# Last phase of a two-layer graph kernel: finish steps over 2.5 rows, an accumulating transfer for the residual, eight split slots

### What does this kernel compute?

```python
# layer 0
x = _layernorm(x + (x @ W_self.T + (adj @ x) @ W_neigh.T + b), axis=-1)
# layer 1
A_t = adj + eye(n)
D_inv = where(A_t.sum(axis=1) > 0, A_t.sum(axis=1) ** -0.5, 0)
HW = x @ W.T + b
x = _layernorm(x + relu((D_inv[:, None] * A_t * D_inv[None, :]) @ HW), axis=-1)
```

### Which lines change?

- The finish steps of a row are placed later: relu 8 halves, statistics 11 and scale 18 halves after the row's end (before 6, 6 and 10), with tighter places for rows 13 and 14.
- DVE's residual add of rows 0 to 14 is gone. POOL issues a transfer that reads the layer-0 output from DRAM and adds it onto the relu result in SBUF; two buffers (`feat` and `h`) take turns. The 15 loads of `x1_back` into SBUF ahead of the last phase are gone.
- The split slots of the phase are eight: four in the freed part of `z_hi`, and the four before.
- In the first pair, the two halves of column 15 of row 0 come behind six tiles (12 halves) in place of four tiles, and the `EARLY` steps are spread wider. Row 1 accumulates in `ps_late[1]`.
- POOL stores a row's result after it has issued the next row's transfer, and does not wait for the store to land; ACT and DVE wait for it before they write `g_raw`.

The diff, cut to its core:

```diff
-    PAIRS = [(0, 1), (1, NB // 2)]
     BASE2 = base1(NS)
+    LAST_ROW = base1(NS - 1) + (SB - 1) * row_tiles(NS - 1)
+    PER_ROW = 2 * SB
+    PER_PAIR = 2 * PER_ROW
     USUAL = dict(add=2, turn=3, low=5, fetch=7, norm=7, scale=10, g=11, round=12, split=13)
-    EARLY = dict(add=0, turn=1, fetch=4, norm=4, low=5, g=6, scale=6, round=7, split=7)
-    FINISH = dict(add=1, turn=2, relu=6, residual=6, scale=10)
+    EARLY = dict(add=2, turn=1, fetch=5, norm=5, low=5, g=9, round=9, split=10, scale=13)
+    FINISH = dict(add=2, turn=3, relu=8, stats=11, scale=18)
+    FINISH_LAST = {NB - 3: dict(add=2, turn=3, relu=7, stats=9, scale=15),
+                   NB - 2: dict(add=1, turn=1, relu=5, stats=8, scale=9)}
+    FINISH_FROM = {0: PER_PAIR - 2, 1: PER_PAIR + 2}
     def pair_halves(first):
-        order = [(0, q) for q in range(2 * SB)] + [(1, q) for q in range(2 * SB)]
+        order = [(0, q) for q in range(PER_ROW)] + [(1, q) for q in range(PER_ROW)]
         if first:
-            row0, row1 = order[:2 * SB], order[2 * SB:]
-            order = row0[:-2] + row1[:2] + row0[-2:] + row1[2:]
+            row0, row1 = order[:PER_ROW], order[PER_ROW:]
+            order = row0[:-2] + row1[:-2] + row0[-2:] + row1[-2:]
         return [(k, row, q) for k, (row, q) in enumerate(order)]
-    def finish_steps(first, k, pair):
-        steps = []
-        for name, after in FINISH.items():
-            if first:
-                if k == 2 * SB + 2 + after:
-                    steps.append((name, 0))
-            elif k % (2 * SB) == after % (2 * SB):
-                steps.append((name, pair * 2 + k // (2 * SB) - 1 - after // (2 * SB)))
-        return steps[::-1]
-    LEFT0 = [name for name, after in FINISH.items() if 4 * SB <= 2 * SB + 2 + after and after < 2 * SB]
-    LEFT_LAST = [name for name, after in FINISH.items() if after >= 2 * SB]
+    def all_steps():
+        for row in range(NB - 1):
+            start = FINISH_FROM.get(row, PER_ROW * (row + 1))
+            for name, after in FINISH_LAST.get(row, FINISH).items():
+                yield start + after, row, name
+    def finish_steps(pair):
+        return [(at % PER_PAIR, name, row - 2 * pair)
+                for at, row, name in sorted(all_steps()) if at // PER_PAIR == pair]
+    def alike():
+        spans = []
+        for pair in range(NB // 2):
+            if pair > 2 and finish_steps(pair) == finish_steps(pair - 1):
+                spans[-1] = (spans[-1][0], pair + 1)
+            else:
+                spans.append((pair, pair + 1))
+        return spans
+    PAIRS = alike()
+    LEFT = [(row, name) for at, row, name in sorted(all_steps()) if at >= PER_ROW * NB]
...
-        x1_back = z_hi[:, :, :, :].bitcast(fp32)
         low_back = z_lo[:, :, :, :].bitcast(fp32).rearrange("p j c f -> p j (c f)")
-        relu_v = feat[:, :].rearrange("p (c f) -> p c f", c=KC)
+        h_of = [feat[:, :].rearrange("p (c f) -> p c f", c=KC), h[:, :, :]]
+        def slot_z(n):
+            j = column(n * PER_ROW)
+            return [z_hi[:, j + d:j + d + HALF, :, :].rearrange("p a c f -> p a (c f)") for d in (0, HALF)]
+        slots = [slot_z(n) for n in range(RING)] + [[a_hi[:, n, :, :], a_lo[:, n, :, :]] for n in range(RING)]
+        def z_slot_free(n):
+            return 2 * LAST_ROW + place(NS - 1, None, PER_ROW * (n + 1) - 1) + 1
...
+        def bank_of(row):
+            return acc0 if row == 0 else ps_late[1] if row == 1 else (acc1, acc0)[row % 2]
...
+            def split_last(pair, k):
+                half = 2 * BASE2 + pair * PER_PAIR + k
+                if k % 2 == 0:
+                    act.wait_ge(s_raw[k // 2 % RAW],
+                                (16 // RAW) * (BASE2 + pair * 2 * SB) + 16 * (k // 2 // RAW + 2))
+                if isinstance(pair, int) and pair == 0 and k < RING:
+                    act.wait_ge(s_used, z_slot_free(k))
+                else:
+                    act.wait_ge(s_used, half - len(slots) + 1)
+                hh = k % 2
+                nc.scalar.activation(slots[k % len(slots)][0],
+                                     raw[:, k // 2 % RAW, hh * HALF * MB:(hh + 1) * HALF * MB]
+                                     .rearrange("p (c m) -> p c m", c=HALF), ACT.Copy).then_inc(s_hi, 1)
+            def relu(row, parity):
                 act.wait_ge(s_tr, NB + row + 1)
-                act.wait_ge(s_stat, NB + row)
+                if isinstance(row, int) and row == 1:
+                    act.wait_ge(s_x1, NB)
+                elif not (isinstance(row, int) and row == 0):
+                    act.wait_ge(s_y, row - 1)
                 for c in range(KC):
-                    last = nc.scalar.activation(relu_v[:, c, :], tr_v[:, c, :], ACT.Relu,
+                    last = nc.scalar.activation(h_of[parity][:, c, :], tr_v[:, c, :], ACT.Relu,
                                                 scale=dinv[:, bass.ds(row * KC + c, 1)])
                 last.then_inc(s_relu, 1)
-            def finish(row):
+            def finish(row, parity):
                 act.wait_ge(s_rstd, NB + row + 1)
-                act.wait_ge(s_yfree, row + 1)
+                if not (isinstance(row, int) and row == 0):
+                    act.wait_ge(s_yst, 16 * row)
                 for c in range(KC):
-                    last = nc.scalar.activation(g_raw[:, c, :], h[:, c, :], ACT.Identity,
+                    last = nc.scalar.activation(g_raw[:, c, :], h_of[parity][:, c, :], ACT.Identity,
                                                 bias=shift[:, c:c + 1], scale=pow_out[:, c:c + 1])
                 last.then_inc(s_y, 1)
             for lo, hi in PAIRS:
...
+            for row, name in LEFT:
+                if name == "relu":
+                    relu(row, row % 2)
+                if name == "scale":
+                    finish(row, row % 2)
+            relu(NB - 1, (NB - 1) % 2)
...
+            def stats2(row, parity):
+                dve.wait_ge(s_rstd, NB + row)
+                statistics(s_res, 16 * (row + 1), START2 + row + 1, h_of[parity])
             def residual(row):
                 dve.wait_ge(s_relu, row + 2)
-                if not (isinstance(row, int) and row == 0):
-                    dve.wait_ge(s_y, row)
-                from_x1 = x1[:, :, :]
-                if not (isinstance(row, int) and row == NB - 1):
-                    from_x1 = x1_back[:, bass.ds(row, 1), :, :].rearrange("p o c f -> p (o c) f")
-                nc.vector.tensor_tensor(h[:, :, :], relu_v, from_x1, ALU.add).then_inc(s_dve, 1)
-                statistics(s_dve, 2 * row + START2 + 1, 2 * row + START2 + 2)
+                nc.vector.tensor_tensor(h[:, :, :], h[:, :, :], x1[:, :, :], ALU.add).then_inc(s_dve, 1)
+                dve.wait_ge(s_rstd, NB + row)
+                statistics(s_dve, START2 + row + 1, START2 + row + 2)
...
-            add_low(acc1, 2 * BASE2 + 2 * SB * NB, NB - 1)
+            add_low(bank_of(NB - 1), 2 * BASE2 + PER_ROW * NB, NB - 1)
+            for row, name in LEFT:
+                if name == "stats":
+                    stats2(row, row % 2)
             residual(NB - 1)
-            dve.wait_ge(s_yfree, NB)
+            dve.wait_ge(s_yst, 16 * (NB - 1))
             normalise(g_raw, s_y, 2 * NB)
...
-                    pool.dma_start(x1_back[:, j, :, :].rearrange("p c f -> p (c f)"), x1_spill[j, :, :]
-                                   ).then_inc(s_back, 16)
                     pool.dma_start(low_back[:, j, :], low_spill[j, :, :]).then_inc(s_back, 16)
...
-            with pool.Fori(0, NB - 1) as row:
-                powers2(row)
-                store_y(row)
-                landed(s_yst, s_yfree, row)
+            def add_x1(row, parity):
+                pool.wait_ge(s_relu, row + 2)
+                pool.sem_inc(s_apart, 1)
+                pool.dma_start(h_of[parity].rearrange("p c f -> p (c f)"), row_of(x1_spill, row),
+                               accum_op=ALU.add).then_inc(s_res, 16)
+            add_x1(0, 0)
+            powers2(0)
+            with pool.Fori(0, NB // 2 - 1) as pair:
+                for n in (1, 2):
+                    add_x1(2 * pair + n, n % 2)
+                    store_y(2 * pair + n - 1)
+                    powers2(2 * pair + n)
+            store_y(NB - 2)
             powers2(NB - 1)
...
-                        bank = acc1 if second else acc0
-                        half = 2 * BASE2 + pair * 4 * SB + k
-                        if q == 0 and not first:
-                            pe.wait_ge(s_ot, row - 1)
-                        elif q == 0 and second:
+                        bank = bank_of(lo * 2 + second)
+                        half = 2 * BASE2 + pair * PER_PAIR + k
+                        if q == 0 and lo * 2 + second == 0:
+                            pe.wait_ge(s_oa, NB)
+                        elif q == 0 and lo * 2 + second == 1:
+                            pe.wait_ge(s_lowsum, late_rows(NS))
+                        elif q == 0 and lo * 2 + second == 2:
```

(116 more changed lines are left out.)

### What did one profiled run look like?

How to read it: one execution, slowest core, us unless ns; L and a number is a source line. 1 busy time by engine, 2 the same in 40 slices (tenths; PEclk the granted TensorE clock), 3 DMA queues, 4 the chain that set the end, 5 groups by cost and what they waited for, 6 DMA issues and landing times.

```text
span 1535.5 us, 21303 instructions
## 1 busy us (share of the span) xinstructions
PE 1487.5 (97%) x6658; PEld 1215.2 (79%) x6658; DVE 1148.0 (75%) x1355; ACT 945.3 (62%) x1050; POOL 232.5 (15%) x279
## 2 busy tenths in 40 slices
PE   7999999999999999999999999999999999998996
PEld 6877788888888888888888888888888887776764
DVE  5988897877879767776776776766766766878785
ACT  5777675665757555565656565555555554767665
POOL 0011100101010102010010200200200222243342
PEclk9999999999999999999999999999999999999998
DMA  8988997988879788877877786786787898888883
GB/s 307 391 346 343 357 373 293 345 325 327 343 275 383 291 298 297 321 291 293 327 290 297 292 323 258 276 324 254 290 304 274 331 378 309 301 316 305 298 315 132
DMA packets 72530, 475.80 MB, mean 310 GB/s; under 512 B 9200, under 2 KB 10352, under 8 KB 18736
## 3 DMA queue, kind: packets, MB, share of 16 engines
q1 hardware_dynamic: 62016, 441.02, 76.0%
q0 software_dynamic: 10480, 34.35, 6.3%
HBM read 458.03 MB, written 17.30 MB: 310 GB/s over the span
## 4 chain that ended last, share of the span: by engine, by line
PE 80%; POOL 6%; DVE 5%; issue 4%; ACT 3%; DMA 1%; SPq 0%; DVEq 0%; ACTq 0%; POOLq 0%
PE acc L773 40%; PE acc L778 20%; PE ps_late L773 11%; PE ps_late L778 6%; DVE a_lo L477 2%; POOL pow_out L660 2%; ACT a_hi L340 1%; ACT wide L405 1%; POOL pow_in L657 1%; DVE stats L490 1%; PE acc L789 1%; POOL shift L656 1%; POOL shift L663 1%; PE ps_hw L804 1%; DVE h L598 1%
## 5 line engine op out<-in xcount | busy, mean ns | idle before, releaser
L477 DVE TENSOR_TENSOR a_lo<-raw,a_hi 128x1024 fp32r<-128x1024 f32 x832 | 1005.2, 1223 | 321.5 <-ACT a_hi L340 282.5
L340 ACT ACTIVATE a_hi<-raw 128x1024 fp32r<-128x1024 f32 x832 | 866.5, 1059 | 442.8 <-PE acc L778 364.7
L773 PE MATMUL acc<-a_hi,z_lo 128*128 128x512 f32 x1024 | 405.6, 396 | 1.7 <-ACT a_hi L340 1.7
L773 PE MATMUL acc<-a_hi,z_hi 128*128 128x512 f32 x1024 | 398.9, 390 | 0.0
L778 PE MATMUL acc<-a_lo,z_hi 128*128 128x512 f32 x1024 | 317.2, 391 | 4.8 <-DVE a_lo L477 4.3
L773 PE MATMUL acc<-a_hi,g_lo 128*128 128x512 f32 x640 | 253.9, 397 | 7.0 <-ACT a_hi L340 7.0
L773 PE MATMUL acc<-a_hi,g_hi 128*128 128x512 f32 x640 | 250.0, 391 | 0.0
L778 PEld LDWEIGHTS acc<-a_lo,z_hi 128*128 128x128 f32 x1024 | 191.2, 188 | 49.7 <-DVE a_lo L477 10.3
L773 PEld LDWEIGHTS acc<-a_hi,z_lo 128*128 128x128 f32 x1024 | 192.3, 188 | 44.7 <-issue 2.6
L773 PEld LDWEIGHTS acc<-a_hi,z_hi 128*128 128x128 f32 x1024 | 192.4, 188 | 42.2 <-issue 2.9
L778 PE MATMUL acc<-a_lo,g_hi 128*128 128x512 f32 x640 | 201.4, 396 | 14.4 <-DVE a_lo L477 13.5
(11 more groups left out here) (83 smaller groups left out, 617.3 us busy)
## 6 DMA issues: line engine op xcount, KB each, us to landing
raw<-tiles SPq DMA_DIRECT2D x416, 1024.0 KB, 4.9
low_spill<-low POOLq DMA_DIRECT2D x35, 256.0 KB, 3.3
low<-low_spill POOLq DMA_DIRECT2D x20, 256.0 KB, 3.3
raw<-x_t SPq DMA_DIRECT2D x4, 1024.0 KB, 10.5
wide<-x_t POOLq DMA_DIRECT2D x16, 256.0 KB, 3.7
x_spill<-x POOLq DMA_DIRECT2D x15, 256.0 KB, 2.7
z_hi<-x_spill POOLq DMA_DIRECT2D x15, 256.0 KB, 5.3
z_lo<-low_spill POOLq DMA_DIRECT2D x15, 256.0 KB, 6.0
```

The lines of the kernel that those rows point to most:

```text
L340: nc.scalar.activation(a_hi[:, n, :, :], raw[:, t % RAW, hh * HALF * MB:(hh + 1) * HALF * MB] .rearrange("p (c m) -> p c m", c=HALF), ACT. ...
L477: nc.vector.tensor_tensor(a_lo[:, n, :, :], raw[:, t % RAW, hh * HALF * MB:(hh + 1) * HALF * MB] .rearrange("p (c m) -> p c m", c=HALF), a ...
L773: nc.tensor.matmul(acc[:, :], part[:, c, :], a_hi[:, n, c, :], start=first and c + k == 0, stop=False)
```

### How long did it take before?

| what | us |
|---|---|
| time, median of 3 | 1535.53 |
| span of the profiled execution | 1535.5 |
| PE busy over the span | 1487.5 (97%) |
| DVE busy over the span | 1148.0 (75%) |
| ACT busy over the span | 945.3 (62%) |
| first half of the last phase starts on PE | 1291.39 |
| last half's last matmuls end on PE | 1522.3 |
| row 14: relu starts / scale starts / store issued | 1516.46 / 1523.32 / 1525.70 |
| row 15: relu starts / POOL starts its scale / DVE normalises | 1524.87 / 1528.92 / 1530.95 |

### What was expected?

The prediction took the order of the finish steps, not PE or the transfers, to bound the last phase. Savings of 25.5 + 3 - 2.5 = 26 us gave 1509.5 us, range 1502 to 1519.

### Faster or slower?

Change in run time: +0.81%.

The kernel became slower: 1547.38 us (median of 4 runs, 1544.13 to 1549.48) against 1535.42 us for the kernel before on the same chip, ratio 1.0081, 95% interval 1.0069 to 1.0092. The forecast was 1509.5 us.

The account below looks back on a forecast made before the run.

Parts of the forecast that it names:

- The scale's wait leaves ScalarE's path: Last phase: ACT's 4.25 us wait per row for POOL's chain goes, with the scale 8 halves later and slots doubled.
- Rows come down to 12.75 us: Last phase: rows of 14.57 us fall to 12.75 us, 1.8 us less in each of 14 rows, 25.5 us.
- The strongest way to slower: Accumulating transfer lands late behind 1 MB loads; DVE stands some 4 us per row; about 1551 us; all slower outcomes 0.04.
- The accumulation costs at most its bytes twice: Last-phase rows: if accumulating 0.26 MB costs its bytes twice, a row takes 13.3 us; 12.75 us was taken.
- The first pair gives 3 us: First pair: PE's 2.08 us wait and the slow clock behind it go, some 3 us, as row 15's steps have 12 halves.
- The tail gives 2.5 us back: End: row 14's statistics stand behind row 15's add on DVE, so later steps slip; about 2.5 us lost.

### Why was the prediction wrong?

**Main cause.** The accumulating transfer of the layer-0 output takes 6.8 to 8.6 us from issue to landing beside the 1 MB loads, and it was put inside two closed chains of waits, each running from one row's statistics round to the next row's. On VectorE the statistics wait for it, the remainders of the splits stand behind them, buffers come free late, loads, relu and the next transfer leave late. On GpSimd the next row's transfer stands behind this row's scale: statistics 1.4 us, scale and issue 5.3 us, landing 7.3 us, together 14.06 us in the row traced, where a row without the transfers took 12.37 us. (The length of the chain over VectorE was not read.) The kernel after took 1547.38 us, with rows of 15.02 us where they had been 14.55 us. With the transfers left out it took 1507.21 us. With both chains opened and the transfers kept (statistics three halves later, next transfer issued ahead of this row's scale, with ScalarE's scale four halves later) it took 1522.82 us, with rows of 12.95 us, though the transfers landed in 8.8 and 8.9 us. Either edit alone gave 1538.36 and 1537.53 us.

- *The scale's wait leaves ScalarE's path: held.* ScalarE waited 6.7 us for it in the stretch from 1330 to 1510 us, against 51.6 us before.
- *Rows come down to 12.75 us, set by the rate of the transfers, 25.5 us less in 14 rows: this step failed.* The rows took 15.02 us, 5.2 us more in eleven rows. The step priced the accumulating transfer by its bytes (0.26 MB, or twice that) and gave it no landing time and no place in the engines' orders. Bytes were not the limit: the transfers were busy 0.85 of the time from 1328 to 1400 us and 0.91 from 1400 to 1472 us. With both chains opened the sum is nearly met: rows of 12.95 us with the transfers busy 1.00 of the time at 370 GB/s, where the forecast had 12.75 us.
- *The strongest way to slower, a stand of about 4 us at the statistics in every row: this is what happened.* It was given a chance of 0.04 as part of all slower outcomes. VectorE stood 44.9 us in twelve rows, 3.7 us a row, and the price was close: rows of 15.7 us and 1551 us, against 15.02 us and 1547.38 us measured.
- *The accumulation costs at most its bytes twice, rows of 13.3 us: mis-sized, as it acts through the landing.* With the transfer overwriting in place of accumulating, it landed 1.3 to 1.7 us earlier (5.5 and 6.9 us), rows took 13.47 us and the kernel 1531.46 us, 15.9 us less than the kernel after. GpSimd's queue then took 10.5% of the transfer engines' time for 7.34 MB, against 14.3% for 6.29 MB. The rest of the lateness is not the accumulation's: with no such transfers at all, the 256 KB stores beside the loads still landed in 6.6 us, against 2.8 us before.
- *The first pair gives 3 us: held as far as it can be read.* Its wait went. In place of 2.08 us, PE waited 0.64 us there, and its granted clock from 1300 to 1328 us was 1.00 in place of 0.94. From the phase's start to the turn of row 2 PE took 45.26 us in place of 47.71 us and did one half (1.35 us) more, 3.8 us in all; the pair's part of it can't be read apart from row 2's.
- *The tail gives 2.5 us back: held.* From the last half's end to the end of the span it took 16.0 us in place of 13.2 us, 2.8 us more. Ahead of it stands a loss that the sum did not have: row 13's statistics stand ahead of row 14's add in VectorE's order and wait for their transfer, and PE stood 5.09 us at the turn of row 14.

The Trainium skill, page "DMA: Bandwidth & Descriptors", section "Issuing engines are not separate DMA queues", says that transfers of all engines run on the same 16 DMA engines and interleave. The trace agrees: with no accumulating transfer in the phase, stores issued by GpSimd landed in 2.8 us in the kernel before, where the transfers ran at 306 GB/s under rows of 14.55 us, and in 6.6 us with the accumulating transfers left out, where they ran at 358 to 371 GB/s under rows of 12.37 us.

The same page, section "SWDGE vs HWDGE vs iDMA", says that only GpSimd can issue a transfer that accumulates. No run here tries another engine.

Two things stay open. Why the landing grows from 2.8 to 7 us beside the loads was not taken apart: queueing behind the loads fits, as the loads' own landing grew with it from 4.9 to 6.7 us, but it was not measured by itself. And of the 15.6 us between the kernel with both chains opened and the one without transfers, the stand of PE at the turn of row 14 is 6.92 us in the trace, and rows of 12.95 us in place of 12.37 us are 6.4 us in eleven rows; that these rows are held by the transfers' rate is argued from their share of 1.00 and not shown.

### What carries over to other kernels?

Before an add is moved from an engine into a transfer, take the landing time of a small transfer at the load that the faster kernel will have, not at today's, and place its consumer that much later in the consumer's own order. Then walk each closed chain through all in-order engines once round: its length is a lower bound of the row, however idle every engine and queue looks. An edit that opens one of two chains shows less than its worth: here the two gave 9.0 and 9.9 us alone and 24.6 us together.

### What was not expected of the hardware?

- The same plain 256 KB store landed in 2.8 us with the transfers busy 0.82 of the time (kernel before), and in 6.6 us with them busy 0.94 to 0.97 (accumulating transfers left out).
- Accumulating onto SBUF took 1.3 to 1.7 us longer to land than overwriting the same 256 KB (6.8 and 8.6 us against 5.5 and 6.9 us).
- One PE wait of 3.96 us (at 1342.57) was followed by matmuls at the lower level of the clock: in the window from 1342 to 1356 us the mean granted clock was 0.78 of 2.4 GHz, and two matmuls spanned 1.22 us where 0.73 us is usual after a wait. From the turn ahead of that wait to the one behind it PE took 19.16 us, where the same stretch without waits took 12.24 us (1397.32 to 1409.56): 3.0 us more than the wait itself. The rows with shorter waits around it, from 1356 to 1384 us, kept 1.00.
